# Rounded gate products and a packed second feed-forward product in a fused recurrent and attention kernel

## What was changed

The gate products of sequences 1 to 14 take a rounded part and a rest: ScalarE rounds the conv result behind the first Gelu of the turn, GpSimd forms the rest ahead of its last chunk, and each product is three float32r matmuls. The 85 rows of chunk 2 leave 43 rows of the array free; DMA packs the rows of the rest into them, so `down` has eight matmuls instead of nine for sequences 0 to 14. The last chunk is split second (order 0, 2, 1). ScalarE splits all three chunks at the end of the same turn.

```diff
+        def order(b):
+            return (0, 2, 1) if b < NB - 1 else (0, 1, 2)
 ...
 def down(l, b):                                   # TensorE
+                if b < NB - 1:
+                    for j in range(2):
+                        e.wait_ge(s_hxhi, 3 * m + 2 * j + 1)
+                        e.wait_ge(s_hxlo, 3 * m + 2 * j + 1)
+                        for p, q in THREE:
+                            mm(ps[:, bank, :], w2r[:, q, j, :], hxr[:, b % 2, p, j, :], j == 0 and p > 0, False)
+                    e.wait_ge(s_ph[b % 2], 16 * ((8 - b % 2) * l + b // 2 + 1))
+                    e.wait_ge(s_pk, 48 * (l * (NB - 1) + b + 1))
+                    mm(ps[:, bank, :], w2r[:, 0, 2, :], hxr[:, b % 2, 0, 2, :], False, False)
+                    mm(ps[:, bank, :], w2r[0:127, 1, 2, :], hxr[0:127, b % 2, 1, 2, :], False, True).then_inc(s_y, 1)
+                    return
+            def gate_product(b, g):
+                if not 0 < b < NB - 1:
+                    return mm(ps[:, 7, :], wr[:, g, :], cv[b % 2])
+                mm(ps[:, 7, :], wrr[:, 1, g, :], cvr[:, 0, :], True, False)
+                mm(ps[:, 7, :], wrr[:, 0, g, :], cvr[:, 0, :], False, False)
+                if g == 0:
+                    e.wait_ge(s_cvlo, b)
+                return mm(ps[:, 7, :], wrr[:, 0, g, :], cvr[:, 1, :], False, True)
 ...
+            def round_cv(b):                      # ScalarE
+                e.wait_ge(s_gi, b)
+                e.wait_ge(s_cv, 3 * (b + 1))
+                act(cvr[:, 0, :], cv[b % 2], ACT.Copy).then_inc(s_cvhi, 1)
 ...
                 for b in range(NB + 3):           # ScalarE's turns
-                    if l and 0 < b < NB:
-                        split_hx(l, b - 1, 0)
-                        split_hx(l, b - 1, 1)
                     if b < NB:
                         gelu(l, b, 0)
+                    if l == 0 and 0 < b < NB - 1:
+                        round_cv(b)
+                    if b < NB:
+                        gelu(l, b, 1)
                     if l == 0 and b == 2:
                         square_mean(l, NB - 1, 7)
-                    if 0 < b < NB:
-                        split_hx(l, b - 1, 2)
-                    if b < NB:
-                        gelu(l, b, 1)
 ...
                             conv(b + 1)
-                            split_hx(l, b, 0)
-                            split_hx(l, b, 1)
+                            for j in order(b):
+                                split_hx(l, b, j)
 ...
                     if l and b < NB - 1:
+                        for j in order(b):
+                            split_hx(l, b, j)
                         rec_scale(b)
 ...
             def hidden(l, b, j):                  # VectorE
-                    e.wait_ge(s_hxlo, 3 * (m - 1) + j + 1)
+                    e.wait_ge(s_hxlo, 3 * (m - 1) + order(b - 1).index(j) + 1)
 ...
             def split_hx(l, b, j):                # GpSimd
+                if j == 2 and b < NB - 1:
+                    if l or b:
+                        e.wait_ge(s_pk, 48 * (l * (NB - 1) + b))
+                    tt(lo2[0:n, :], hxf[0:n, j, :], hxr[0:n, b % 2, 0, j, :].bitcast(F32), ALU.subtract).then_inc(s_hxlo, 1)
+                    return
+            def rest_cv(b):
+                e.wait_ge(s_cvhi, b)
+                tt(cvr[:, 1, :], cv[b % 2], cvr[:, 0, :].bitcast(F32), ALU.subtract).then_inc(s_cvlo, 1)
 ...
-                        for j in range(3):
-                            split_hx(l, b - 1, j)
+                        for q in range(3):
+                            if l == 0 and b < NB - 1 and q == 2:
+                                rest_cv(b)
+                            split_hx(l, b - 1, order(b - 1)[q])
 ...
+            def pack(l, b):                       # the DMA queue
+                m = l * NB + b
+                e.wait_ge(s_hxhi, 3 * m + 2)
+                first, second = hxr[:, b % 2, 0, 2, :].bitcast(F32), hxr[:, b % 2, 1, 2, :].bitcast(F32)
+                rest = lo2.bitcast(F32)
+                e.dma_start(second[0:85, :], first[0:85, :]).then_inc(s_ph[b % 2], 16)
+                e.wait_ge(s_hxlo, 3 * m + 2)
+                e.dma_start(first[85:127, :], rest[0:42, :]).then_inc(s_pk, 16)
+                e.dma_start(second[85:127, :], rest[42:84, :]).then_inc(s_pk, 16)
+                e.dma_start(first[127:128, :].rearrange("p (s k) -> p s k", s=16), rest[84:85, :].rearrange("p (s k) -> p s k", s=16)).then_inc(s_pk, 16)
```

More of the change, by code:

```diff
@@ L88, in program @@
             room = sp_("room", [128, L])
-            sp_("kept", [128, 2048 - L])
+            wrr = sp_("wrr", [128, 2, 2, 128], F32R)
+            cvr = sp_("cvr", [128, 2, L], F32R)
             hnr = sp_("hnr", [128, 2, 2, L], F32R)
@@ L110, in program @@
         gl = [side[:, 0, :], side[:, 1, :], room[:]]
+        lo2 = hT[:, 1, 0, :]
         ti = oT[:, 1, :]
@@ L116, in program @@
         w1h = [norm[:, 128 + h * HID:128 + (h + 1) * HID] for h in range(2)]
+        w2x = norm[:, 2 * L - 128:2 * L]
         w2 = norm[:, 3 * L - 384:3 * L].rearrange("p (j d) -> p j d", j=3)
@@ L192, in program @@
         s_xin = [sem("s_xin0"), sem("s_xin1")]
-        s_xz, s_idf, s_tab0, s_tab, s_qks, s_mask, s_wts, s_w1, s_w2, s_gam, s_wq1, s_wq2, s_hsh, s_h2, s_xa, s_row, s_rb = (
+        s_xz, s_idf, s_tab0, s_tab, s_qks, s_mask, s_wts, s_w1, s_w2, s_gam, s_wq1, s_wq2, s_hsh, s_h2, s_xa, s_row, s_rb, s_pk = (
             sem(n_) for n_ in ("s_xz", "s_idf", "s_tab0", "s_tab", "s_qks", "s_mask", "s_wts", "s_w1", "s_w2", "s_gam", "s_wq1", "s_wq2", "s_hsh", "s_h2", "s_xa",
-                               "s_row", "s_rb"))
+                               "s_row", "s_rb", "s_pk"))
         s_wq0 = [sem(f"s_wq0{c}") for c in range(3)]
@@ L199, in program @@
         s_out = [sem("s_out0"), sem("s_out1")]
+        s_ph = [sem("s_ph0"), sem("s_ph1")]
         s_qkv, s_vm, s_sim, s_tpq, s_tpk, s_tpp, s_av = (
@@ L210, in program @@
                                "s_hnhi", "s_gl", "s_r", "s_ti", "s_w2hi", "s_hxhi", "s_cv0", "s_h0hi"))
-        s_dec, s_rt0, s_rt, s_osq, s_rms0, s_rms, s_s, s_th = (
-            sem(n_) for n_ in ("s_dec", "s_rt0", "s_rt", "s_osq", "s_rms0", "s_rms", "s_s", "s_th"))
+        s_dec, s_rt0, s_rt, s_osq, s_rms0, s_rms, s_s, s_th, s_wrhi, s_cvhi = (
+            sem(n_) for n_ in ("s_dec", "s_rt0", "s_rt", "s_osq", "s_rms0", "s_rms", "s_s", "s_th", "s_wrhi", "s_cvhi"))
         s_cst, s_tabm, s_t2, s_ss0, s_ss, s_nm, s_rd, s_kt, s_wlo, s_w2lo, s_h0, s_hxlo1 = (
@@ L218, in program @@
         s_hn = [sem("s_hn0"), sem("s_hn1")]
[L219 to L223, removed]
+        s_hxf, s_xf, s_cv, s_xi, s_a2n, s_hs, s_osum, s_eg, s_em, s_eo, s_wrlo = (
+            sem(n_) for n_ in ("s_hxf", "s_xf", "s_cv", "s_xi", "s_a2n", "s_hs", "s_osum", "s_eg", "s_em", "s_eo", "s_wrlo"))
+        s_zero, s_nmr, s_nrm, s_add, s_tn, s_pn, s_hi, s_h, s_hnlo, s_a2, s_in, s_hxlo, s_wlo1, s_tabm1, s_pm, s_po, s_cvlo = (
+            sem(n_) for n_ in ("s_zero", "s_nmr", "s_nrm", "s_add", "s_tn", "s_pn", "s_hi", "s_h", "s_hnlo", "s_a2", "s_in", "s_hxlo", "s_wlo1", "s_tabm1", "s_pm", "s_po", "s_cvlo"))
         def tensor(e):
@@ L440, in up @@
                     up_in(l, b, j)
-                    if l == 0 and b == 2 and j == 0:
+                    if l == 0 and b == 2 and j == 1:
                         e.wait_ge(s_xi, 2)
@@ L466, in down @@
                 k.then_inc(s_y, 1)
-            def gates(b):
-                e.wait_ge(s_cv, 3 * (b + 1))
+            def gate_product(b, g):
[6 more added lines that the diff above has]
+                return mm(ps[:, 7, :], wrr[:, 0, g, :], cvr[:, 1, :], False, True)
+            def gates(b):
+                if 0 < b < NB - 1:
+                    e.wait_ge(s_cvhi, b)
+                else:
+                    e.wait_ge(s_cv, 3 * (b + 1))
+                if b == 1:
+                    e.wait_ge(s_wrlo, 1)
                 if b == 0:
@@ L475, in gates @@
                     e.wait_ge(s_xi, b)
-                mm(ps[:, 7, :], wr[:, 0, :], cv[b % 2]).then_inc(s_gr, 1)
+                gate_product(b, 0).then_inc(s_gr, 1)
             def gates2(b):
                 e.wait_ge(s_r, b + 1)
-                mm(ps[:, 7, :], wr[:, 1, :], cv[b % 2]).then_inc(s_gi, 1)
+                gate_product(b, 1).then_inc(s_gi, 1)
             def end_turn(b):
@@ L811, in gates2, with round_wr @@
                 act(tanh_in(b), ps[:, 7, :], ACT.Tanh, scale=0.5, bias=hbi).then_inc(s_ti, 1)
+            def round_wr():
+                e.wait_ge(s_tpk, NT)
+                act(wrr[:, 0, :, :], wr[:, 0:2, :], ACT.Copy).then_inc(s_wrhi, 1)
+            def round_cv(b):
+                e.wait_ge(s_gi, b)
+                e.wait_ge(s_cv, 3 * (b + 1))
+                act(cvr[:, 0, :], cv[b % 2], ACT.Copy).then_inc(s_cvhi, 1)
             def end_turn(b):
@@ L905, in scalar @@
                     if i == (3 if l else 7):
-                        e.wait_ge(s_w2, 16 * (l + 1))
```

(50 more changed lines are left out.)

## What the kernel has to compute

```python
xn = layernorm(x)                                # x: 16 sequences x 512 x 128
# recurrent branch
c = causal_conv4(xn) + conv_b
r, i = sigmoid(c @ W_r.T + b_r), sigmoid(c @ W_i.T + b_i)
a = sigmoid(log_a) ** (8 * r)
h_t = a_t * h_(t-1) + sqrt(1 - a_t**2) * i_t * c_t
s = rmsnorm(h @ W_out.T) * gamma
# two layers, on xn
for l in range(2):
    x_ = x_ + local_attention(shift(x_)) @ wo
    g  = layernorm(shift(x_)) * ln_g + ln_b
    a, b = split(g @ w1 + b1)                    # 341 columns each
    x_ = x_ + (a * gelu(b)) @ w2 + b2
out = x + s * silu(x_)
```

## Baseline

| what | value |
|---|---|
| time, median of three | 1272.28 us |
| profiled execution's own time | 1272.77 us |
| its span in the profile | 1271.0 us |
| PE, ACT, POOL, DVE busy | 97%, 91%, 87%, 83% |
| PE busy in 526 to 640 us (first feed-forward stage) | 112.97 of 114.00 us |
| PE busy in 1142 to 1250 us (second feed-forward stage) | 104.44 of 108.00 us |
| hidden product of a chunk on DVE (L1202) | 0.75 us |
| start of the conv on ACT (L798): to the next instruction | 0.71 us |
| rounding of a chunk on ACT (L792) | 0.62 us, two in a row 1.14 |
| tanh of a gate (L811), Gelu (L783) on ACT | 0.66 us, 0.69 us |
| rest of a chunk on POOL (L1393) | 1.30 us |
| scale (L1245), add (L1254) at the end on DVE | 0.70 us, 0.69 us |

### One profiled run, no edit

How to read it: one execution, slowest core, us unless ns; L and a number is a source line. 1 busy time by engine, 2 the same in 40 slices (tenths; PEclk the granted TensorE clock), 3 DMA queues, 4 the chain that set the end, 5 groups by cost and what they waited for, 6 DMA issues and landing times.

```text
span 1271.0 us, 39556 instructions
## 1 busy us (share of the span) xinstructions
PE 1237.2 (97%) x14443; PEld 1007.1 (79%) x14443; DVE 1057.1 (83%) x1937; ACT 1150.3 (91%) x3651; POOL 1103.1 (87%) x780
## 2 busy tenths in 40 slices
PE   8999999999999998999989999999999999999997
PEld 4888888888888887667768888888888888887776
DVE  7888888888888886677778999999999999984777
ACT  5999999999999999787769999999999999998886
POOL 4899999999999998477679999999999999984775
PEclk9999999999999999999989999999999999999999
DMA  5222223322232231020011222222222222111323
GB/s 172 53 65 74 73 74 81 79 73 73 73 82 75 67 79 44 26 63 2 1 30 39 54 63 59 57 56 56 57 56 56 61 59 60 48 43 37 89 79 88
DMA packets 64129, 78.59 MB, mean 62 GB/s; under 512 B 7872, under 2 KB 38144, under 8 KB 63936
## 3 DMA queue, kind: packets, MB, share of 16 engines
q1 hardware_dynamic: 63936, 76.06, 23.2%
HBM read 21.72 MB, written 4.26 MB: 20 GB/s over the span
## 4 chain that ended last, share of the span: by engine, by line
PE 86%; ACT 5%; POOL 4%; DVE 2%; issue 2%; DMA 0%; ACTq 0%; SPq 0%; DVEq 0%; POOLq 0%
PE ps L228 68%; PE ps L278 10%; PE ps L288 4%; PE ps L291 4%; POOL t L1393 2%; ACT P L734 2%; POOL P L1393 1%; DVE t L1075 1%; PE ps L233 0%; ACT sqk L710 0%; PE ps L493 0%; ACT PT L726 0%; DMA norm<-X 0%; POOL hxr L1393 0%; DVE t L1086 0%
## 5 line engine op out<-in xcount | busy, mean ns | idle before, releaser
L734 ACT ACTIVATE P<-ps,nm 128x128 f32<-128x128 f32 x1024 | 344.4, 418 | 0.0
L228 PE MATMUL ps<-wqkv,hT 128*128 128x512 f32 x1152 | 317.1, 412 | 7.2 <-DVE t L1075 5.6
L1393 POOL TENSOR_TENSOR t<-t 128x1024 f32<-128x1024 f32 x128 | 305.9, 2390 | 15.9 <-DVE t L1075 10.2
L1393 POOL TENSOR_TENSOR P<-P,rden 128x512 f32<-128x512 f32 x256 | 290.3, 1144 | 25.3 <-DVE rden L1112 23.2
L1393 POOL TENSOR_TENSOR t<-t,rr 128x1024 f32<-128x1024 f32 x128 | 244.0, 1906 | 23.0 <-ACT rr L719 21.9
L228 PEld LDWEIGHTS ps<-wqkv,hT 128*128 128x128 f32 x1152 | 202.8, 190 | 69.6 <-issue 22.5
L734 ACT ACTIVATION_READ_ACCUMULATOR P<-ps,nm 128x1 f32 x1024 | 235.9, 230 | 0.0
L1086 DVE TENSOR_TENSOR t<-ps,tabl 128x512 f32<-128x512 f32 x256 | 164.2, 683 | 40.6 <-ACT sqk L710 37.8
L1393 POOL TENSOR_TENSOR hxr<-hxf,hxr 128x512 fp32r<-128x512 f32 (+1 forms) x93 | 118.3, 1295 | 76.6 <-ACT hxr L792 76.6
L1105 DVE TENSOR_REDUCE nm<-ps 128x4 f32<-128x512 f32 x256 | 173.7, 680 | 6.2 <-PE ps L228 6.1
L726 ACT ACTIVATE PT<-ps 128x1024 f32<-128x1024 f32 x128 | 129.7, 1014 | 29.4 <-PE ps L278 29.2
(11 more groups left out here) (156 smaller groups left out, 2538.7 us busy)
## 6 DMA issues: line engine op xcount, KB each, us to landing
Vs<-Vn SPq DMA_DIRECT2D x224, 128.0 KB, 2.3
B<-rows SPq DMA_DIRECT2D x32, 256.0 KB, 3.1
side<-in_x SPq DMA_DIRECT2D x17, 256.0 KB, 3.0
A<-X SPq DMA_DIRECT2D x16, 256.0 KB, 2.5
norm<-X SPq DMA_DIRECT2D x32, 128.0 KB, 2.2
norm<-X SPq DMA_DIRECT2D x32, 127.8 KB, 2.3
hsh<-X SPq DMA_DIRECT2D x31, 128.0 KB, 2.3
hsh<-X SPq DMA_DIRECT2D x31, 127.8 KB, 2.3
```

Source lines behind the costliest of these rows:

```text
L228: return e.matmul(o, lhsT, rhs, start=start, stop=stop, skip_group_check=True)
L734: k = act(P[:, g, :], ps[:, 3 + s, (g % 4) * 128:(g % 4 + 1) * 128], ACT.Exp, bias=nm[:, g:g + 1], accum_out=den(s)[:, g % 4:g % 4 + 1])
L1393: return e.tensor_tensor(o, a, b_, op)
```

## Timing with the edit

The kernel now needs 0.71% more time.

The changed kernel took 1281.76 us (median of six runs, 1278.94 to 1283.74) against 1272.23 us before (median of six). The ratio is 1.0071, 95% interval [1.0056, 1.0085]: slower by 9 us. The profiled execution took 1283.74 us at a span of 1282.0 us; before it was 1272.77 us at 1271.0 us, so the profiled pair lies 11 us apart. The profiled execution after is the slowest of its six; lowest against lowest, 1278.94 against 1271.25 us, the difference is 7.7 us.

What follows compares the result with a forecast made beforehand. TensorE paced both feed-forward stages before; the change was to close a loop across engines in each. 1272.3 - 1.5 (first layer) + 6 (second layer) = 1276.8 us, range 1264 to 1284 us.

Steps and rivals of the forecast that it cites:

- -1.5 us in the first layer's feed-forward stage: First layer's feed-forward: 0.2 us saved in each of 13 turns, 2.6 us, of which tail work takes back about 1.
- +6 us in the second's: Second layer's feed-forward: 0.55 us more in each of 13 turns, +7, less about 1 at the start.
- +7 us in the steady turns: Second layer: a closed loop of 7.25 us over TensorE's 6.69 adds 0.55 us in each of 13 turns.
- -1 us at the start: Second layer's feed-forward stage: about 1 us saved at its start, taken off the +7.
- loop of 7.25 us: Second layer's round: roundings 1.14, scaling 1.27, tanh 0.60, gate, scale and add 2.1, three products 2.1, handing over 0.1.
- The packing DMA: Both layers' down products: packing lands about 2.3 us after its issue, before TensorE needs it.
- loop of 7.8 us: First layer's round: two GpSimd subtractions of 1.27 us, chunk 1's product, then ScalarE's steps; saves 0.2 of 7.99 us.
- tail work: First layer: work on ScalarE and GpSimd that takes back about 1 us of the 2.6 us saved.
- TensorE's own turn: Feed-forward stages: TensorE alone would allow about 6.9 us a turn in the first layer and 6.5 us in the second.

## Review

### Why the prediction was right on the side and small on the size

The kernel was forecast slower by 4.5 us, as the sum of -1.5 us in the first layer's feed-forward stage and +6 us in the second's; it came out slower by about 9 us (1281.76 against 1272.23 us, ratio 1.0071). The main cause is the second layer's part: with that alone put back to nine matmuls and the old order of ScalarE, the kernel took 1273.41 us, ratio 1.0003. Two things in it cost: ScalarE's order, in which the scaling of 1.27 us lies in a loop through ScalarE and VectorE, 0.50% or 6.4 us, and the packing DMAs, about 0.3%. With both taken away the kernel took 1271.17 us, ratio 0.9989.

That the second layer's sum came near is in part luck. The forecast had +7 us in the steady turns and -1 us at the start. In the profiled pair, cut at the down products, the ten steady turns gave +3.05 us, the last turn +0.87 us, and the first four turns, forecast to save, +4.95 us (33.98 against 29.03). The turns were sized too high, and the start had the wrong sign.

The loop in the second layer. The forecast said that ScalarE's roundings and scaling ahead of the end tanh, with VectorE's gate ahead of the next products, would close a loop of 7.25 us over TensorE's 6.69. The loop closed and is 7.00 us long: gate, scale and add 2.07, three hidden products 2.06, two roundings 1.06, scaling 1.17, tanh 0.61, handing over 0.03. Roundings, scaling and handing over were each 0.07 to 0.10 us shorter than forecast (the forecast's own terms add up to 7.31, not 7.25). Over 6.69 this is 0.31 us a turn, and only ten turns, from the fifth down product to the fifteenth, ran at it: 3 us where 7 were forecast for 13 turns. With only the scaling moved behind the tanh the turns fell to 6.49 us, packing included, and the time to 1276.11 us, ratio 1.0021: this order alone costs 0.50%, 6.4 us. It is more than the 3 us, as the loop also hides what the saved matmul brings, 6.49 in place of 6.69 us a turn, and stretches the last turn. By the profiles the ten turns took 4.7 us less with the scaling moved (69.98 to 65.29), the last 1.1 us less (3.31 to 2.21), and the first four 0.5 us less (33.98 to 33.52).

The packing DMA. The forecast said that it lands before TensorE needs it in both layers. This is the step that failed, in the second layer; in the first no wait of TensorE for these DMAs shows. In the first turn of the second layer TensorE stood 2.70 us in front of the last two matmuls of the down product:

```profile
1162.50 1.28 POOL L1445 TENSOR_TENSOR hT<-hxf,hxr 85x512 fp32r<-85x512 f32 x1
...
1163.81 0.85 SPq L1708 DMA_DIRECT2D hxr<-hT  x1
...
1165.50 0.56 SPq L1710 DMA_DIRECT2D hxr<-hT  x1
...
1169.06 0.71 PE L236 MATMUL ps<-hxr,w2r 128*128 128x512 f32 x2 [2.70 <-DMA hxr<-hT]
...
1170.71 5.51 PE L236 MATMUL ps<-hnr,w1r 128*128 128x512 f32 x18
...
1191.26 0.55 SPq L1710 DMA_DIRECT2D hxr<-hT  x1
...
1193.64 0.70 PE L236 MATMUL ps<-hxr,w2r 128*128 128x512 f32 x2 [1.34 <-DMA hxr<-hT]
```

The rest of chunk 2 was ready at 1163.78. Its three DMAs were issued one behind another until 1166.06, and the last landed at about 1169.0, behind two input loads of 256 KB issued at 1161.59. In the fourth turn the rest was ready at 1189.60, the last DMA was issued at 1191.26, and TensorE, which had waited 1.34 us, went on at 1193.61. From the rest to the landing this is 4.0 us in the fourth turn and 5.3 us in the first, and not the 2.3 us from one issue to its landing that the forecast had; whether the two input loads made the difference no run shows. The Trainium skill ("DMA: Bandwidth & Descriptors", Anatomy of one DMA) puts the fixed part of a DMA that GpSimd issues at about 2.0 us; these are issued by SyncE. The 2.35 us from the last issue to TensorE's going on in the fourth turn are near it, and the 1.64 us from the first issue to the third (1189.62 to 1191.26) come on top. With the packing DMAs of the second layer left out the kernel took 1278.34 us, ratio 1.0045, so they cost 0.26%, 3.3 us, and 0.32% with the scaling moved. They cost it mainly in the first turns; in the steady ones TensorE's wait is 0.23 to 0.37 us and off the path, and the turns were 7.00 us without them too.

The lower clock behind a wait. The forecast had no term for it. Behind the 2.70 us of waiting TensorE's granted clock fell to 0.62 in the mean of 1170 to 1174 us, a time at its lower level of 1.2 GHz, and the 18 up matmuls took 5.51 us in place of 4.4 (start and end, length, then the busy us of PE, PEld, DVE, ACT and POOL, the granted clock, DMA share, GB/s):

```profile
1170.00:1174.00 4.00, 4.00 (x18) 2.64 (x11) 1.67 (x4) 1.02 (x3) 1.56 (x2) 0.62 0.29 84
```

Such a fall is not the packing's alone. With the packing DMAs left out the clock stayed at 1.00 there, but fell later in the stage, behind a wait of 1.88 us for VectorE, to 0.64 in 1178 to 1182 us, and 18 up matmuls took 5.69 us there. The 3.3 us for the packing are the difference of two kernels whose profiles both have such a fall.

The first layer. The forecast said that two GpSimd subtractions in a row before the chunk product close a loop of 7.8 us, which saves 0.2 us a turn of 7.99, and that tail work takes 1 us back: -1.5 us. The loop closed, at 7.58 us in the last three of the ten steady turns; the first four of them ran at 7.44 us, and three in between took 7.70 to 8.00 us. The ten turns gained 3.8 us (79.93 to 76.10), the last two 0.6, and the first three lost 3.7 (26.07 to 29.72), so that the stage gained 0.8 us in the profiled pair; put against the runs with the second layer restored, it is nothing that can be measured (ratio 1.0003 [0.9987, 1.0018]). The step that was sized wrong is the 1 us of tail work: the first three and the last two turns together lost 3.0 us, and the ten turns between gained more than the 2.6 us forecast. Ahead of the second down product TensorE's gate product waited 1.51 us for VectorE's variance, which now comes behind the second chunk's product, and that product behind GpSimd's rest of the chunk, which ended at 532.53. Ahead of the third, two table loads of ScalarE lie ahead of the tanh and the new rounding of the conv result; before, TensorE's wait in that turn was 0.24 us, now it is 1.44 us for ScalarE's rounding and 0.62 us for GpSimd's rest:

```profile
532.66 0.75 DVE L1248 SCALAR_TENSOR_TENSOR hxf<-ps,b1g,side 128x512 f32<-128x512 f32 x1 [1.68 <-ACT room L816]
...
533.65 0.29 DVE L1183 TENSOR_TENSOR norm<-ps,norm 128x128 f32<-128x128 f32 x1
...
534.09 0.93 PE L236 MATMUL ps<-cvr,wrr 128*128 128x512 f32 x3 [1.51 <-DVE norm L1183]
...
538.03 1.28 ACT L724 ACT_TABLE_LOAD   x1
...
540.09 1.28 ACT L727 ACT_TABLE_LOAD   x1
...
541.38 0.66 ACT L844 ACTIVATE ps<-ps,ab 128x512 f32<-128x512 f32 x1
...
543.24 1.27 POOL L1445 TENSOR_TENSOR cvr<-oT,cvr 128x512 fp32r<-128x512 f32 x1 [3.65 <-ACT cvr L853]
```

From the first load to the tanh behind the second are 3.35 us, and GpSimd stood for 3.65 us. The Trainium skill ("ScalarE: Activation LUTs", What ACT_TABLE_LOAD costs) gives 1.28 us for a load and 1.38 us of drain; the load agrees (1.28 us in both rows), while the tanh behind the second load starts 1.29 us after the load's start (540.09 to 541.38), so that no further drain shows here and the measurement decides. With the rest of the conv result left out on GpSimd, the three first turns fell to 25.03 us and the kernel took 1274.12 us, ratio 1.0012 against 1.0071. The waits of 1.51 and 0.62 us were gone then, but the one for ScalarE's rounding behind the table loads was still 1.46 us: with GpSimd's rest or without it, TensorE waits there for the new rounding on ScalarE.

TensorE's own turn. The forecast had TensorE allow about 6.9 us in the first layer and 6.5 us in the second. The second is right (6.49). The first was too low: with the rest left out TensorE is the pace and takes 7.45 us. Eighteen up matmuls start 4.19 us before the gate product, down follows 0.69 behind it, the second gate product 1.86 behind that, and up 0.71 behind that. Three passes of about 0.2 us less than before (one in down, one in each gate product) are about the fall from 7.99 to 7.45; the forecast's 6.9 took off another 0.5 us without a reason. This left at most 0.5 us a turn to be won in the first layer even with the loop open.

Not settled: how much of the remaining 0.18% of the second layer with the scaling moved (1.0021 against 1.0003) is the first wait for DMA, and how much the lower clock behind it. Leaving the DMAs out gave 0.32% there (1.0021 to 0.9989), both together. Nor is it shown why three turns of the first layer took 7.70 to 8.00 us and not 7.58; in one of them GpSimd had 1.9 us of other work, on an operand of the next attention stage (593.08 to 595.07).

### What to carry to other kernels

Before work is moved on an engine that is not the bottleneck, follow the loop from one turn to the next through every engine and add its steps: here the order of three groups on ScalarE, roundings, scaling and tanh, decided between a turn of 6.49 and one of 7.00 us, with the same work on every engine. A matmul saved by means of DMA is worth 0.2 us in a turn, and one wait of 2.7 us for the first such DMA takes more than a dozen of them. One-time work in a turn (table loads, a variance) that was nearly hidden before has to be priced again when steps are put behind it.

### What the runs showed of the hardware

At the head of the second attention stage TensorE stands twice, for 1.4 us and then for 1.4 us (before) or 2.2 us (after), waiting for VectorE, in code that the change did not touch, and its granted clock falls around there. When it fell and how long it stayed down differed from execution to execution. Before, the clock was already down in 656 to 661 us (0.58 in the mean) and back at 1.00 in 666 to 671; after, it was 1.00 in 656 to 661 and 0.50, the lower level of 1.2 GHz, in 666 to 671. The stretches 661 to 666 and 666 to 671 us, before and then after:

```profile
661.00:666.00 5.00, 5.00 (x52) 4.43 (x45) 3.65 (x5) 1.93 (x8) 5.00 (x4) 0.74 0.00 0
666.00:671.00 5.00, 4.50 (x70) 3.78 (x72) 3.61 (x10) 4.78 (x18) 2.57 (x3) 1.00 0.23 52
```

```profile
661.00:666.00 5.00, 5.00 (x37) 4.63 (x30) 4.47 (x7) 2.30 (x9) 5.00 (x4) 0.51 0.00 0
666.00:671.00 5.00, 5.00 (x13) 3.63 (x12) 1.49 (x2) 1.87 (x9) 1.88 (x2) 0.50 0.18 41
```

One tile of attention took 12.6 us there after (675.23 - 662.64, from one scaling of q and k to the next) and 9.5 us before (672.10 - 662.56). This is 3 us of the profiled pair's 11. It belongs to no part of the change: of the six edits of the changed kernel, five had 1.00 in 666 to 671 us in their profiled execution, and one, without the packing DMAs and with the scaling moved, had 0.50 and took 1274.96 us against that kernel's median of 1271.17. It goes with the spread of each kernel's runs (1271.07 to 1277.07 us over twenty runs of before), and it is why this single pair of profiles overstates the loss. The six runs of the changed kernel split in the same way: three at a mean granted clock of 0.991 or 0.992 took 1282.32 to 1283.74 us, three at 0.996 or 0.997 took 1278.94 to 1281.19 us.
